# Attention over channels, 8 images: another order in the set-up, and one root moved at the end

## The diff under test

The load of `w_qkv` moves to the front of the queue of x, and the other small loads on ScalarE's queue get another order. `BY_ACT` has 15 chunks instead of 12, from slot 4 to 13. VectorE's own chunks of the first 12 slots (24 of one half, `OWN` of the other) are aggregated apart, and ScalarE's results are placed behind them; before, both kinds of the first 14 slots were aggregated together. The last slot is loaded as two DMAs, each with a semaphore. VectorE's pieces of set-up work stand between other slots. ScalarE scales `g_mat` and `l_mat` in step 4 of the main loop. The root of the last step stands behind the first of four evacuations. `split_m` works by halves, and each of an image's first two mixes waits for its own. The unread matmuls are spread otherwise.

```diff
--- before.py
+++ after.py
@@ -49,8 +49,11 @@
 MEAN = AGGR + 4
 FOLD = 8
 
-BY_ACT = [(5, 1), (6, 1), (7, 1), (8, 0), (8, 1), (9, 1), (10, 0), (10, 1), (11, 1), (12, 0), (12, 1), (13, 1)]
-LATE = 14
+BY_ACT = [(4, 1), (5, 1), (6, 1), (7, 1), (8, 0), (8, 1), (9, 0), (9, 1), (10, 0), (10, 1), (11, 0), (11, 1), (12, 1),
+          (13, 0), (13, 1)]
+EARLY = 12
+
+OWN = 2 * EARLY - sum(i < EARLY for i, _ in BY_ACT)
 
 Y_SCALE = 64.0
 W_SCALE = 1024.0
@@ -210,7 +213,7 @@
         setup_scaled = sem("setup_scaled")
         first_low = sem("first_low")
         act_setup = sem("act_setup")
-        first_in = [sem(f"first_in{i}") for i in range(N // SLOT)]
+        first_in = [sem(f"first_in{i}") for i in range(N // SLOT + 1)]
         xa_in = [sem(f"xa_in{i}") for i in range(XAS)]
         xs_in = [sem(f"xs_in{i}") for i in range(PLACES)]
         stored = [sem(f"stored{i}") for i in range(OUTS + XSS)]
@@ -321,8 +324,14 @@
...
+            with nc.allow_non_contiguous_dma(reason="small parameters"):
+                sp.dma_start(wt[:, :, 0:C], w_qkv.rearrange("(t p) c -> p t c", p=PAIR)).then_inc(consts_in, 16)
+            for i in range(N // SLOT - 1):
                 sp.dma_start(first_slot(i), x_v[0, :, :, i * SLOT:(i + 1) * SLOT]).then_inc(first_in[i], 16)
+            for h in range(2):
+                sp.dma_start(unit_x(IUNITS - 2 + h), x_v[0, :, :, N - SLOT + h * UNIT:N - SLOT + (h + 1) * UNIT])\
+                  .then_inc(first_in[N // SLOT - 1 + h], 16)
 
             def load_unit(v):
                 if v - XAS >= IUNITS:
@@ -444,23 +453,22 @@
 
         @block.scalar
         def _(act):
-            act.dma_start(tab[:, :], consts[:, 0:C_KEPT]).then_inc(consts_in, 16)
             act.dma_start(tab2, consts[:, C_KEPT:]).then_inc(consts_in, 16)
 
             with nc.allow_non_contiguous_dma(reason="small parameters"):
-                act.dma_start(wt[:, :, 0:C], w_qkv.rearrange("(t p) c -> p t c", p=PAIR)).then_inc(consts_in, 16)
-                act.dma_start(vlw, vln_w.rearrange("(one h) d -> one (h d)", one=1).to_broadcast([P, C])).then_inc(consts_in, 16)
-                act.dma_start(vlb, vln_b.rearrange("(one h) d -> one (h d)", one=1).to_broadcast([P, C])).then_inc(consts_in, 16)
                 act.wait_ge(setup_cleared, 1)
                 act.dma_start(rows[:, 0, :], b_qkv.rearrange("(t p) -> t p", p=PAIR)).then_inc(consts_in, 16)
                 for i, kln in ((1, kln_w), (2, kln_b)):
                     act.dma_start(rows[:, i, :].rearrange("t (r d) -> t r d", r=2)[:, :, 0:D],
                                   kln.rearrange("(t r) d -> t r d", r=2)).then_inc(consts_in, 16)
-
-            def sums_of(slots):
+                act.dma_start(vlw, vln_w.rearrange("(one h) d -> one (h d)", one=1).to_broadcast([P, C])).then_inc(consts_in, 16)
+                act.dma_start(vlb, vln_b.rearrange("(one h) d -> one (h d)", one=1).to_broadcast([P, C])).then_inc(consts_in, 16)
+            act.dma_start(tab[:, :], consts[:, 0:C_KEPT]).then_inc(consts_in, 16)
+
+            def sums_of(first, end):
 
                 for n, (i, h) in enumerate(BY_ACT):
-                    if i in slots:
+                    if first <= n < end:
                         act.wait_ge(first_in[i], 16)
                         c = first_slot(i)[:, 1, h * UNIT:(h + 1) * UNIT]
                         if n:
@@ -477,9 +485,10 @@
             nc.scalar.activation(klb, small[0:PAIR, 2 * PAIRS:3 * PAIRS], ACT.Copy).then_inc(setup_kl, 1)
             nc.scalar.activation(wt[:, :, C], small[0:PAIR, 0:PAIRS], ACT.Copy).then_inc(setup_kl, 1)
             act.wait_ge(setup_center, 2)
-            sums_of(range(5, 8))
+            sums_of(0, 1)
             act.wait_ge(setup_w, 1)
             nc.scalar.activation(brow, prod[0:1, 2, 0:KV], ACT.Copy).then_inc(setup_brow, 1)
+            sums_of(1, 2)
             act.wait_ge(setup_g, 1)
             nc.scalar.activation(ws[:, 0, :], prod[:, 0, 0:KV], ACT.Copy).then_inc(setup_copied, 1)
             nc.scalar.activation(ws[:, 1, :], prod[:, 1, 0:KV], ACT.Copy).then_inc(setup_copied, 1)
@@ -487,16 +496,20 @@
             nc.scalar.activation(g_mat[:, 1, :], blend[:, 1, 0:C + 1], ACT.Copy).then_inc(act_setup, 1)
             act.wait_ge(setup_w, 2)
             nc.scalar.activation(ws[:, 2, :], prod[:, 3, 0:KV], ACT.Copy).then_inc(setup_copied, 1)
-            sums_of(range(8, 11))
+            sums_of(2, 8)
             act.wait_ge(setup_ws, 3)
             for a in range(HALVES):
                 nc.scalar.activation(w_hi[:, a, :], ws[:, a, :], ACT.Copy).then_inc(setup_hi, 1)
             nc.scalar.activation(bias[:, :], ws[:, 2, :], ACT.Copy, scale=Y_SCALE).then_inc(setup_hi, 1)
-            sums_of(range(11, LATE))
-            act.wait_ge(setup_inv, 1)
-            for g in range(2):
-                nc.scalar.activation(g_mat[:, g, :], g_mat[:, g, :], ACT.Copy, scale=gl_inv[:, g:g + 1]).then_inc(setup_scaled, 1)
-                nc.scalar.activation(l_mat[:, g, :], l_mat[:, g, :], ACT.Copy, scale=gl_inv[:, 2 + g:3 + g]).then_inc(setup_scaled, 1)
+            sums_of(8, len(BY_ACT))
+
+            def scale_rows():
+                act.wait_ge(setup_inv, 1)
+                for g in range(2):
+                    nc.scalar.activation(g_mat[:, g, :], g_mat[:, g, :], ACT.Copy,
+                                         scale=gl_inv[:, g:g + 1]).then_inc(setup_scaled, 1)
+                    nc.scalar.activation(l_mat[:, g, :], l_mat[:, g, :], ACT.Copy,
+                                         scale=gl_inv[:, 2 + g:3 + g]).then_inc(setup_scaled, 1)
 
             def group_std(b):
                 act.wait_ge(group_sum, 2 * b + 2)
@@ -573,21 +586,27 @@
                 v, a = ((w + 5) // 2, 0) if w % 2 else ((w + 4) // 2, 1)
                 if v < B * IUNITS:
                     normalise(v, a)
+                if w == 4:
+                    scale_rows()
                 if w == APART:
                     roots(w - 1)
                 if w < STEPS:
                     squares(w)
                 if 1 <= w < APART:
                     roots(w - 1)
+                if w == STEPS - 1:
+                    evacuate(mixes(w + 1)[0])
+                    roots(w)
                 for k in mixes(w + 1):
-                    evacuate(k)
+                    if w != STEPS - 1 or k > mixes(w + 1)[0]:
+                        evacuate(k)
                 if w + 3 < STEPS:
                     high(w + 3)
                 if j == MEAN + 1 and b + 1 < B:
                     group_std(b + 1)
                 if 1 <= b <= B and j == 1 + later(b):
                     copy_u(b - 1)
-                if APART <= w < STEPS:
+                if APART <= w < STEPS - 1:
                     roots(w)
 
         @block.vector
@@ -599,21 +618,21 @@
                 ins.then_inc(dve_step, 1)
                 dve.wait_ge(dve_step, count[0])
 
-
-            placed = [0, len(BY_ACT)]
+            placed = [0, 0]
 
             def first_stats(slots):
                 for i in slots:
-                    dve.wait_ge(first_in[i], 16)
-                    for half in range(HALVES):
-                        for h in range(SLOT // UNIT):
+                    for h in range(SLOT // UNIT):
+                        if h == 0 or i == N // SLOT - 1:
+                            dve.wait_ge(first_in[i + h], 16)
+                        for half in range(HALVES):
                             if half == 1 and (i, h) in BY_ACT:
                                 continue
                             dve.bn_stats(stats[:, half, placed[half], :],
                                          first_slot(i)[:, half, h * UNIT:(h + 1) * UNIT]).then_inc(stats_done, 1)
                             placed[half] += 1
 
-            by_act = stats[:, 1, 0:len(BY_ACT), :].rearrange("p n (k i) -> p n k i", k=2)
+            by_act = stats[:, 1, OWN:OWN + len(BY_ACT), :].rearrange("p n (k i) -> p n k i", k=2)
             wide_act = [P, len(BY_ACT), 2]
 
             dve.memset(acc[:, :], 0.0)
@@ -622,19 +641,21 @@
             first_stats(range(0, 1))
             dve.wait_ge(stats_done, 4)
             for i, scale in enumerate((-1.0 / 32, -1.0)):
-                dve.tensor_scalar(center[:, i:i + 1], stats[:, 1, len(BY_ACT), 1:2], scale, None,
+                dve.tensor_scalar(center[:, i:i + 1], stats[:, 1, 0, 1:2], scale, None,
                                   ALU.mult).then_inc(setup_center, 1)
-            first_stats(range(1, 10))
+            first_stats(range(1, 7))
 
             dve.wait_ge(setup_copied, 3)
             own(dve.tensor_reduce(wmax, ws.rearrange("p i (h j) -> p i h j", j=J), AX.X, ALU.max,
                                   apply_absolute_value=True))
             own(dve.tensor_tensor(wmax[:, 0, :], wmax[:, 0, :], wmax[:, 1, :], ALU.max))
             dve.tensor_tensor(wmax[:, 0, :], wmax[:, 0, :], wmax[:, 2, :], ALU.max).then_inc(setup_wmax, 1)
+            first_stats(range(7, 8))
```

(65 more changed lines are left out.)

## What the kernel has to compute

```python
def _gn(v, G=32, eps=1e-5):            # over groups of 8 channels and all 16384 pixels
    g = v.reshape(B_, G, C_ // G, H_, W_)
    m, s = mean(g), var(g)             # axes (2, 3, 4)
    return (g - m) / sqrt(s + eps)
y = _gn(x)
qkv = einsum('bchw,oc->bhwo', y, w_qkv) + b_qkv      # o = 768, 16 heads of 3 x 16
q, k, v = split(qkv)
k = layernorm(k) * kln_w + kln_b       # over the 16 of a head
v = layernorm(v) * vln_w + vln_b
kv = einsum('bnhd,bnhe->bhde', k, v) / n             # n = 16384
out = x + einsum('bnhd,bhde->bnhe', q, kv)
```

## Baseline

| | us |
|---|---|
| time, median of 3 runs (lowest to highest) | 2214.69 (2214.05 to 2219.96) |
| the profiled execution: its time, its span | 2217.35, 2215.6 |
| busy: TensorE, VectorE, ScalarE, GpSimd | 2144.9, 1657.5, 1650.9, 1428.6 |
| set-up, to the first projection | 67.5 |
| one ScalarE chunk in the set-up, start to start | 1.41 |
| one VectorE chunk (`bn_stats`) in the set-up, median | 0.676 |
| VectorE's set-up work on weight ranges (38.39 to 44.78 us), busy | 5.5 |
| one unread matmul at 59.2 to 63.2 us, start to start | 0.40 |
| ScalarE's four scalings of `g_mat`, `l_mat`, 53.87 to 55.33 us | 1.5 |

### Profiler output for the unedited kernel

The page is one execution under the profiler, slowest core; times in us unless marked ns, Lnnn a source line. Parts: engine busy times, 40 slices in busy tenths (PEclk is TensorE's granted clock), DMA queues, the critical chain, the costliest instruction groups (busy, mean ns, idle before and its releaser), DMA issues.

```text
span 2215.6 us, 62640 instructions
## 1 busy us (share of the span) xinstructions
PE 2144.9 (97%) x25916; PEld 1085.6 (49%) x25916; DVE 1657.5 (75%) x2251; ACT 1650.9 (75%) x2650; POOL 1428.6 (64%) x2066
## 2 busy tenths in 40 slices
PE   4899999999999999999999999999999999999999
PEld 3344444445545555445554455555554455554544
DVE  6899978886888768887787767888688876666610
ACT  4677777777777777777777777777777777777755
POOL 1589966666666666666666666666666666666610
PEclk9999999999999999999999999999999999999999
DMA  9233147664676547664476645676366653333335
GB/s 347 70 104 108 57 145 227 221 205 136 195 228 222 171 135 227 217 221 156 159 222 212 214 131 183 218 218 203 126 209 210 212 185 130 126 131 132 111 143 200
DMA packets 205228, 391.33 MB, mean 177 GB/s; under 512 B 19344, under 2 KB 20624, under 8 KB 204944
## 3 DMA queue, kind: packets, MB, share of 16 engines
q1 hardware_dynamic: 203520, 385.95, 53.7%
q10 hardware_dynamic: 1424, 1.38, 0.2%
HBM read 253.04 MB, written 134.22 MB: 175 GB/s over the span
## 4 chain that ended last, share of the span: by engine, by line
PE 83%; DVE 9%; DMA 3%; issue 2%; POOL 2%; ACT 1%; SPq 0%; POOLq 0%; DVEq 0%; ACTq 0%
PE prod L882 15%; PE prod L884 15%; PE prod L883 15%; PE blend L917 10%; PE blend L919 9%; PE blend L918 9%; PE acc L900 6%; DVE kv L707 3%; DVE sigma L715 2%; DVE stats L655 2%; DMA out<-o_sb 2%; DMA ring<-in_x 1%; DVE sig_kv L721 1%; POOL kv L423 1%; POOL ring L407 1%
## 5 line engine op out<-in xcount | busy, mean ns | idle before, releaser
L707 DVE TENSOR_TENSOR kv<-prod,bias 128x960 f32<-128x960 f32 x512 | 590.8, 1154 | 265.7 <-PE acc L900 143.4
L528 ACT ACTIVATE sq<-kv 128x960 f32<-128x960 f32 x512 | 513.5, 1003 | 346.1 <-DVE kv L707 288.0
L882 PE MATMUL prod<-w_hi,ring 128*128 128x480 f16 x2048 | 750.1, 366 | 14.1 <-POOL ring L407 9.1
L884 PE MATMUL prod<-w_hi,ring 128*128 128x480 f16 x2048 | 749.5, 366 | 1.6 <-issue 1.6
L883 PE MATMUL prod<-w_lo,ring 128*128 128x480 f16 x2048 | 749.5, 366 | 0.2 <-issue 0.2
L715 DVE TENSOR_REDUCE sigma<-sq 128x64 f32<-128x960 f32 x512 | 586.6, 1146 | 142.3 <-ACT sq L528 141.0
L423 POOL TENSOR_TENSOR kv<-kv,sig_kv 128x512 f32<-128x512 f32 x512 | 543.1, 1061 | 101.2 <-DVE sig_kv L721 96.8
L407 POOL TENSOR_TENSOR ring<-xa,ring 128x512 f16<-128x512 f32 x448 | 520.3, 1161 | 3.5 <-ACT ring L522 3.5
L412 POOL TENSOR_TENSOR kv<-sigma,eps_h 128x64 f32<-128x64 f32 x512 | 167.8, 328 | 486.3 <-ACT sigma L534 486.3
L548 ACT ACTIVATE o_sb<-blend,shift,out_scale 128x512 f32<-128x512 f32 x480 | 367.0, 765 | 59.1 <-DMA out<-o_sb 34.2
L917 PE MATMUL blend<-ring,m_hi 128*128 128x512 f16 x1024 | 389.3, 380 | 4.0 <-ACT o_sb L548 2.4
(11 more groups left out here) (136 smaller groups left out, 1069.4 us busy)
## 6 DMA issues: line engine op xcount, KB each, us to landing
out<-o_sb SPq DMA_DIRECT2D x480, 256.0 KB, 3.2
xa<-in_x SPq DMA_DIRECT2D x224, 512.0 KB, 4.5
xs<-in_x SPq DMA_DIRECT2D x416, 256.0 KB, 3.6
ring<-in_x SPq DMA_DIRECT2D x16, 1024.0 KB, 18.5
o_sb<-in_x SPq DMA_DIRECT2D x32, 256.0 KB, 2.6
out<-xs SPq DMA_DIRECT2D x32, 256.0 KB, 2.0
ring<-in_L_conv_w_qkv ACTq DMA_DIRECT2D x1, 768.0 KB
ring<-in_tables ACTq DMA_DIRECT2D x1, 190.0 KB
```

The costliest lines, as they stand in the source:

```text
L528: nc.scalar.activation(sq[:, :].rearrange("p (t h j) -> p t h j", t=GT, j=J), kv[:, s % KVS, :, :, 0:J], ACT.Square).then_inc(squared, 1)
L707: dve.tensor_tensor(kv[:, s % KVS, :, :, 0:J], prod[:, 2 * (s % 2):2 * (s % 2) + 2, 0:KV].rearrange("p t (h j) -> p t h j", j=J), bias[:, ...
L882: pe.matmul(o, hi, w_hi[:, a, :], start=a == 0, stop=False)
L884: ins = pe.matmul(o, lo, w_hi[:, a, :], start=False, stop=a == HALVES - 1)
```

## A guess before measuring

The change was taken to act only at the two ends, with the load bounding only part of the set-up. Terms: -6.3 - 1.8 - 0.6 + 0.7 = -8.0 us, giving 2206.7 us, range 2202.5 to 2211.5.

## On the chip

The kernel needs nearly the same time, 0.27% less.

Over 13 executions of each, the median went from 2216.59 to 2209.25 us; the ratio is 0.9973, with a 95% interval of 0.9965 to 0.9980. By this ratio it is 6.0 us less, between 4.4 and 7.8; the two medians lie 7.3 us apart and the means 7.0. The single profiled execution of after has a span of 2210.9 us and a time of 2212.66 us, the highest of its 13, so the difference of the two profiled spans, 4.7 us, is less than the typical one.

The account below looks back on a forecast made before the run.

Parts of the forecast that it names:

- The main cause: Set-up before the first projection: with the weights ahead of x, the weight chain and VectorE's 5.5 us of set-up work shift forward.
- ScalarE's copies come about 4 us earlier; VectorE waits for ScalarE near 50 us, and the set-up ends 6.3 us earlier: Set-up: ScalarE ends near 52 us, VectorE's last chunk at 55 instead of 61.56, first projection near 61.2: minus 6.3 us.
- TensorE's shorter warm-up returns part: Just ahead of the first projection: it returns part of the 0.6 us that the wider last aggregation costs.
- the base: End of the set-up in the kernel before: first projection at 67.53 us, from which the 6.3 us gain was counted.
- the last root behind one evacuation gives 1.8 us, the split in halves 0.6: Kernel's end: root starts near 2114.5 instead of 2117.68, giving 1.8 us; halves take 0.6 of 1.58 us before last image's first mix.
- scaling the rows in step 4 costs 0.7 us: Main loop, first image, taken as bound: ScalarE's 1.5 us of scaling moves into step 4 and adds 0.7 us.
- the steps between are untouched, so what the ends save should reach the total: Steps between set-up and end: the change acts only at the two ends, so their savings should reach the total.

## Afterwards

### Why the prediction was right in direction and range, and where it missed

The forecast was 2206.7 us, 8.0 us less; measured were 2209.25 us and, by the ratio of 0.9973, 6.0 us less (4.4 to 7.8). A gain of over 0.3% had the chance of 0.66, within 0.3% one of 0.32; measured were 0.27% by the ratio, with an interval that spans 0.3%.

The sum came so near by some luck. The two ends gave 8.1 us where 8.0 were forecast, but three terms were off and offset each other: the set-up 5.9 instead of 6.3, the tail 2.2 instead of 2.4, and the scaling of the rows nothing instead of a cost of 0.7. And not all that the ends gave reached the total.

**The main cause holds: the weights are loaded ahead of x, TensorE uses the small parameters at once, and VectorE takes up its set-up work earlier.** The weights are 0.79 MB of the 1.38 MB of small parameters that went beside x before. The last small load released TensorE at 15.5 us. In the kernel before TensorE started on them at 24.3 us, behind a warm-up that itself waited for VectorE's fourth slot, until 20.6 us. The first projection moved from 67.53 to 60.49 us. With the loads put back beside x and all else kept, they were in at 24.0 us, VectorE stood idle for 8.8 us ahead of its set-up work, and the first bias addition fell back to 70.95 us from 63.12, later than the 70.16 of the kernel before. With the loads alone moved in the kernel before, the warm-up's wait kept, it came at 71.92 us, with the set-up shifted by the 1.4 us that the fourth slot was later. And in the old order VectorE's set-up work starts behind its tenth slot: in a run where nothing else held it, it began at 36.14 us, 2.25 us earlier than in the kernel before and 5.9 later than in after. So the early loads need the rest of the change and the rest needs them; what the missing wait and the new order are worth apart was not run.

**Step "ScalarE's copies come about 4 us earlier; VectorE waits for ScalarE near 50 us, and the set-up ends 6.3 us earlier":** right in mechanism. The copies came 8.6 us earlier (27.34 instead of 35.94 us), twice what was forecast, but VectorE's release of the scaled weights only 6.0 (37.51 instead of 43.50 us), as five of its chunks now stand in between. ScalarE's last sum came at 52.2 us and VectorE's last chunk ended at 55.1, both as forecast. Between the profiled executions the set-up term was 7.04 us, 0.7 more than forecast. The 0.7 lie behind that last chunk, in the term "TensorE's shorter warm-up returns part", some 0.4 us by the forecast's sum. VectorE's wait there for TensorE's group sum, which stands behind unread matmuls, fell by 1.2 us:

```profile
63.65 0.16 DVE L666 COPY gmean<-small 128x2 f32<-128x2 f32 x1 [1.68 <-PE small L865]
```

```profile
56.56 0.16 DVE L687 COPY gmean<-small 128x2 f32<-128x2 f32 x1 [0.47 <-PE small L891]
```

**The step that failed is the base: the 67.53 us were taken as the set-up of the kernel before, and they are that of one of its two kinds of executions.** In the other kind the 32 weight matmuls take 4.63 us instead of 7.08 and all that follows comes 2.3 us earlier. One profiled execution shows it; by the mean granted clock 30 of 62 executions were of it, with a median 2.2 us lower. For the executions that after was measured against, the kinds are not known. With the share of the 62, the start of before is 70.16 - 0.48 x 2.28 = 69.1 us, and the set-up gained 5.9 us rather than 7.0. The start of after is no single number either: with its set-up kept and other numbers of unread matmuls, 12 ScalarE chunks or the old tail, the first addition lay between 62.4 and 63.3 us, but for 64.7 with eight more unread matmuls. The kernel after showed one kind only: its 24 warm-up matmuls end at 10 us, TensorE then idles 5.55 us, the granted clock reads 0.50 from 14.0 us on, and the 32 weight matmuls took 7.08 us in each of the six profiled executions that keep its early loads. The Trainium skill, in TensorE: Matmul & The Clock Gate, Part 1, warns of just this: the number of matmuls at the low clock is not the same from run to run of one kernel. This trace agrees, with 4.63 and 7.08 us for the same 32.

**Step "the last root behind one evacuation gives 1.8 us, the split in halves 0.6":** right as a sum to 0.2 us. Counted from the last bias addition, the root started 3.4 us behind it instead of 6.5 and the last accumulation 7.1 instead of 9.0, a gain of 1.9 us; to the end it took 102.3 us instead of 104.5. From the accumulation to the first mix only 0.25 us were won. The split itself gave 0.53: a half's two operations take 0.42 us each where the whole took 0.69 each. But the first of them started 7.80 us behind the accumulation's start instead of 7.52, and that took 0.28 us back.

**Step "scaling the rows in step 4 costs 0.7 us":** wrong, it cost nothing. From the first to the 69th bias addition it took 211.42 us after and 211.41 before. In after VectorE is busy for 97% of that stretch and ScalarE for 77%, so ScalarE had room for the 1.5 us.

**Step "the steps between are untouched, so what the ends save should reach the total":** this failed too, the work is the same but not its time. At the first image change TensorE idles 2.1 us, and in the profiled execution of after the granted clock then fell to 0.50 for some 3 us, which by step 74 had cost 1.2 us against before. It came in 6 of 11 profiled executions: in 5 of the 7 with the new set-up (one of the 7 with the small loads put back beside x) and in 1 of the 4 with the old one. In three others of after's kind, with other numbers of unread matmuls, it also came near the end of the last image and cost 1.2 us of the tail's gain. Each kernel can run with it and without it; whether the change makes it more frequent is not known.

The account: -5.9 (set-up) - 2.2 (tail) = -8.1 us, and -6.9 with one low clock of 1.2 us; measured were -6.0, between -7.8 and -4.4. The kernel with the new set-up and the old tail took 4.7 us less than before. Its profiled execution and this base give 6.3 - 1.0 - 0.4 = 4.9: the start, one low clock, and a tail 0.4 us longer than before's.

**Open:** the steps between the ends, 69th to last bias addition, took from 1826 to 1836 us in the profiled executions without a change to their work that explains it: from 1829.2 to 1835.6 in the seven with the new set-up, from 1826.5 to 1831.1 in the four with the old one. So the new set-up may lengthen these steps by more than the low clock does; the measured total leaves 0.9 us for that, and up to 2.5 within its interval. In the kernel after, ScalarE waited 52.7 us for loads of x there, 40.9 in before:

```profile
ACT xa L513 <- DMA xa<-in_x: 40.9, 61, 1.6
```

```profile
ACT xa L526 <- DMA xa<-in_x: 52.7, 70, 2.3
```

but with the new tail alone in the kernel before it waited 49.6 us and that stretch was the shorter one (1828.8 us). The new tail alone won 5.1 us (3.1 to 7.3) where its profile holds 2.4. After with 4 and with 8 more unread matmuls ahead of the first projection took 3.3 and 0.9 us less than before, where ends and low clocks in their profiles give some 5.9 and 2.8. These deviations of 2 to 3 us are not explained, and whether they belong to a program or to chance was not settled.

### What to carry to other kernels

Read a set-up from more than one execution before its end is used as a base: where short matmuls stand near a change of clock, one program can have two set-ups, 2.3 us apart, and the mean granted clock went with the kind. Parameters that the whole chain needs go ahead of bulk data on its own queue; every wait that stood in for their arrival has to go with the move, and the engines that work on them have to be ordered to take them up early. Here the early loads alone lost 1.8 us of start and all the rest without them 0.8, both together won 7.0, each between single profiled executions. Moving work between two engines is worth no more than the waits it ends: three of 15 chunks given back cost 0.2 us. A premise that the untouched middle of a kernel keeps its time has an error of its own: here it took from 1826 to 1836 us in eleven profiled executions.

### What the runs showed of the hardware that was not expected

The same 32 small fp32 matmuls took 4.63 or 7.08 us, and a warm-up of 24 matmuls that ends 5.5 us ahead of its user did not help: they took 7.08 us behind it each time, with a granted clock of 0.50 from 14.0 us on. An idle of TensorE of 2.1 us at the first image change was followed by half clock in 6 of 11 executions, at 1.0 to 1.3 us each by step 74, and one of 1.98 us near the end of the last image in 3 of 11, at 1.2 us each. The granted clock before its first change is not on record, and the profile then shows 1.00 although the matmuls ran at the slower pace.
